# Eight-core macaron block (FFN, attention, FFN): input chunks first on the transfer queue, up weights cast in three blocks

**Profile.** One profiled execution on the slowest core, in us unless ns is written; L12 is line 12 of the kernel. 1 busy time (PEld: TensorE's weight loads), 2 busy tenths in 40 slices (PEclk: granted clock), 3 DMA queues, 4 the chain that ended last, 5 costly groups with the idle time before them and its releaser, 6 DMA issues.

```text
span 101.0 us, 2825 instructions; the slowest of 8 cores (100.0 to 101.0 us)
## 1 busy us (share of the span) xinstructions
PE 96.2 (95%) x1045; PEld 76.6 (76%) x1046; DVE 77.5 (77%) x299; ACT 73.6 (73%) x223; POOL 49.8 (49%) x93
## 2 busy tenths in 40 slices
PE   6987999999999999999999999999999999999990
PEld 2366975545758897898888889889888897877890
DVE  0596567948695899879899979989989989278561
ACT  5145488869998769976976995897697698584430
POOL 5341154265789754970985690393097064522000
PEclk9999999999999999999999999999999999999999
DMA  1988950000000000000000000000000000000003
GB/s 61 160 136 296 332 235 2 3 6 3 0 0 0 6 0 0 6 3 0 0 6 3 0 0 6 0 0 6 3 0 0 6 0 0 6 0 0 0 3 104
DMA packets 2462, 3.52 MB, mean 35 GB/s; under 512 B 400, under 2 KB 1552, under 8 KB 2448
## 3 DMA queue, kind: packets, MB, share of 16 engines
q1 hardware_dynamic: 2448, 3.34, 11.9%
HBM read 3.08 MB, written 0.26 MB: 33 GB/s over the span
## 4 chain that ended last, share of the span: by engine, by line
PE 85%; DMA 6%; DVE 2%; SPq 2%; issue 1%; POOL 1%; ACT 0%; POOLq 0%
PE bank L918 19%; PE bank L850 16%; PE bank L876 12%; DMA wffn_i<-w_ffn 6%; PE bank L743 6%; PE bank L945 5%; PE bank L811 5%; PE bank L745 4%; PE bank L744 4%; PE bank L830 4%; PE bank L771 3%; PE bank L933 2%; PE bank L827 2%; PE bank L1055 2%; PE bank L766 1%
## 5 line engine op out<-in xcount | busy, mean ns | idle before, releaser
L314 POOL TENSOR_SCALAR prob<-prob,rrec 128x128 f32<-128x128 f32 (+2 forms) x64 | 33.3, 533 | 28.1 <-DVE rrec L616 26.4
L407 ACT ACTIVATE prob<-bank,negm 128x128 f32<-128x128 f32 (+2 forms) x64 | 33.3, 538 | 6.2 <-DVE negm L610 6.0
L610 DVE CUSTOM_DVE_ANT_0 bank<-bank,mask 128x128 f32<-128x128 f32 (+2 forms) x64 | 29.6, 515 | 1.5 <-PE bank L850 1.4
L918 PE MATMUL bank<-pt,v 128*64 128x128 f32 (+1 forms) x288 | 19.4, 288 | 0.0
L918 PEld LDWEIGHTS bank<-pt,v 128*64 128x64 f32 x288 | 16.1, 137 | 3.7 <-issue 2.4
L414 ACT ACTIVATE pt<-bank 128x384 f32<-128x384 f32 (+1 forms) x24 | 12.0, 527 | 4.6 <-PE bank L876 4.6
L621 DVE COPY pt<-bank 128x384 f32<-128x384 f32 (+1 forms) x24 | 13.5, 598 | 2.0 <-PE bank L876 1.8
L407 ACT ACTIVATION_READ_ACCUMULATOR prob<-bank,negm 128x1 f32 x64 | 13.8, 216 | 0.0
L876 PEld LDWEIGHTS bank<-ident,prob 64*128 64x128 f32 x320 | 11.1, 139 | 2.6 <-issue 0.9
L876 PE MATMUL bank<-ident,prob 64*128 64x64 f32 x320 | 12.7, 226 | 0.0
L616 DVE RECIPROCAL rrec<-rsum 128x1 f32<-128x1 f32 (+1 forms) x48 | 7.6, 159 | 3.2 <-ACT prob L407 2.7
(11 more groups left out here) (94 smaller groups left out, 175.2 us busy)
## 6 DMA issues: line engine op xcount, KB each, us to landing
wqk<-w_qk SPq DMA_DIRECT2D x4, 256.0 KB, 7.2
wffn_i<-w_ffn SPq DMA_DIRECT2D x3, 192.0 KB, 5.0
wv<-w_v SPq DMA_DIRECT2D x2, 256.0 KB, 7.0
wo<-w_o SPq DMA_DIRECT2D x1, 512.0 KB, 7.6
xres<-x SPq DMA_DIRECT2D x2, 128.0 KB, 3.0
bout<-b_out SPq DMA_DIRECT2D x1, 128.0 KB, 7.2
out<-xres SPq DMA_DIRECT2D x1, 128.0 KB, 2.1
out<-xres SPq DMA_DIRECT2D x2, 64.0 KB, 1.7
```

The lines of the kernel that those rows point to most:

```text
L314: last = pool.tensor_scalar(cols, cols, stat(rrec, s, i, h), 1.0, ALU.mult, ALU.mult)
L407: last = act.activation(prob[h][:, s % SLOTS, cols], b_s[s % SLOTS][h][:, cols], ACT.Exp, bias=stat(negm, s, i, h), scale=-1.0, accum_out= ...
L610: last = dve.tensor_tensor_reduce(tile, tile, mask[:, SEQ - P * (q + 1):], scale=-1.0, scalar=-MASKED, op0=ALU.add, op1=ALU.min, accum_out ...
L918: last = pe.matmul(into[half(h), dst], v_sb[:, g, kt, head * DH:(head + 1) * DH], turned.rearrange("p b q -> p (b q)"), start=start and kt ...
```

**Starting point.**

| what | value |
|---|---|
| time, median of 3 runs | 102.45 us (102.21 to 102.56) |
| the profiled execution: its own time | 102.77 us |
| its span, slowest core (core 6) | 101.0 us |
| spans of cores 0 to 7 | 100.7, 100.8, 100.4, 100.0, 100.1, 100.2, 101.0, 100.1 us |
| granted TensorE clock, all cores | 0.998 to 1.000 of full speed |
| PE busy on core 6 | 96.2 us, 95% of the span |
| DVE, ACT, POOL busy | 77.5, 73.6, 49.8 us |
| chain of waits, whole span | PE 85%, DMA 6%, DVE 2% |
| read from memory | 3.08 MB, nearly all in the first 15 us |

**Reference program.**

```python
# x: (8, 512, 128); FFN: 128 -> 384 -> 128, integer weights; attention: 16 heads of 64, causal
def _L0_ffn_ref(x, w_gate, w_up, w_down):
    wg, wu, wd = (w.astype(x.dtype) * (1.0 / 127.0) for w in (w_gate, w_up, w_down))
    gate = jnp.einsum('bsd,hd->bsh', x, wg)
    up = jnp.einsum('bsd,hd->bsh', x, wu)
    h = jax.nn.silu(gate) * up
    return jnp.einsum('bsh,dh->bsd', h, wd)

x = x + 0.5 * _L0_ffn_ref(_layernorm(x), w_gate, w_up, w_down)
x = x + attention(_layernorm(x), ln_gamma, ln_beta, w_qkv, w_out, b_out)   # its own layernorm inside
x = x + 0.5 * _L0_ffn_ref(_layernorm(x), w_gate, w_up, w_down)
```

**Modification.** It reorders five lists. On the transfer queue both chunks of x go out first, then gate, up and down weights. On ACT the scaling of chunk 1 moves ahead of the first silu. On DVE the centring of chunk 1 moves ahead of `input_lo(0)`, the scaling of chunk 1 ahead of the cast of the up weights, and this cast is cut into three blocks of 128 columns, each of which signals on its own. On PE the turning of chunk 1 moves from behind the three ups of chunk 0 to ahead of them, and each up waits for its own block of weights.

```diff
--- before.py
+++ after.py
@@ -233,8 +233,8 @@
                 sp.dma_start(wv[:, value_cols(g)], block_of(wv_d, g)).then_inc(v_loaded[g], 16)
 
             load_x(0)
+            load_x(1)
             load_ffn(0)
-            load_x(1)
             load_ffn(1)
             load_ffn(2)
             sp.dma_start(vec[:, :], vec_d).then_inc(vectors_loaded, 16)
@@ -373,8 +373,8 @@
             scaled_input(0)
             normed(0)
             input_hi(0)
+            normed(1)
             silu(0, 0)
-            normed(1)
             silu(0, 1)
             silu(0, 2)
             input_hi(1)
@@ -578,11 +578,13 @@
             stats(1)
             moments(1)
             variances(1, FFN_EPS)
+            centred(1)
             input_lo(0)
-            centred(1)
+            normed(1)
             dve.wait_ge(ffn_loaded[1], 16)
-            dve.tensor_copy(wffn[:, HID:2 * HID], wffn_i[:, HID:2 * HID]).then_inc(up_weights_ready, 1)
-            normed(1)
+            for j in range(HJ):
+                cols = slice((HJ + j) * P, (HJ + j + 1) * P)
+                dve.tensor_copy(wffn[:, cols], wffn_i[:, cols]).then_inc(up_weights_ready, 1)
             for j in range(HJ):
                 hidden(0, j)
             input_lo(1)
@@ -784,8 +786,8 @@
                     gate_up(m, 0, j, xT_lo, False, True).then_inc(gates_done, 1)
 
             def up(m, j):
-                if (m, j) == (0, 0):
-                    pe.wait_ge(up_weights_ready, 1)
+                if m == 0:
+                    pe.wait_ge(up_weights_ready, j + 1)
                 gate_up(m, 1, j, xT_hi, True, False)
                 gate_up(m, 1, j, xT_lo, False, True).then_inc(ups_done, 1)
 
@@ -955,10 +957,10 @@
             ffn_input(0)
             warm(5, bank[3], P)
             gates(0)
+            ffn_input(1)
             up(0, 0)
             up(0, 1)
             up(0, 2)
-            ffn_input(1)
             for j in range(HJ):
                 down(0, j)
             gates(1)
```

**After the run.** Run time stayed within half a per cent, up by 0.35%.

The kernel after the change takes 102.59 us (median of 22 runs) against 102.3 us for the kernel before, measured again beside it (22 runs). The ratio is 1.0035, with a 95% interval of 1.002 to 1.005: slower, by 0.29 us in the medians and 0.36 us by the ratio. One run of the 22 on each side was far longer (113.8 and 115.46 us; in the latter four cores were granted 0.83 to 0.88 of the clock), and such runs count in none of the ratios and mean spans of this document.

What follows compares the result with a forecast made beforehand. The prediction took the down weights' landing to bound the slowest core, 6: its down start stays at 9.46 us, sum zero, and gains on other cores count at most a tenth. Forecast 102.4 us, range 101.95 to 102.95 us.

Steps and rivals of the forecast that it cites:

- Where the change acts: Whole kernel: the change acts on the first 9 us; from there PE runs almost without a gap.
- What bounds the slowest core: Core 6: the down weights' cast waits for their transfer until shortly before 8.90 us; down products stay at 9.46 us.
- The sums of the first FFN: First FFN, core 6: products' start near 8.3 us instead of 8.17, earliest possible down near 8.75 us, as before.
- The low part of chunk 0: DVE, first FFN: centring first delays this work, begun at 6.27 us, by some 0.4 us, and the gates with it.
- The cast of the up weights: DVE, first FFN: a cast of 0.36 us, which the scaling of chunk 1 no longer follows but precedes.
- a gain of up to 0.25 us: Core 0, down start at 9.14 us without waiting for weights: up to 0.25 us won, at most a tenth reaching the time.
- What little is gained from an early x chunk 1: DVE, core 6: chunk 1's statistics at 5.39 us followed other work without idle time, so earlier x gains little.
- The way to slower: First FFN: late gate weights and three cast blocks start the down near 9.9 us, time about 102.9 us; slower's chance 0.24.

**Why the prediction was wrong.**

The prediction was 102.4 us, with a half chance of no change beyond 0.3%. The time came out at 102.59 us against 102.3 us, ratio 1.0035 (1.002 to 1.005). The time lay in the range. But the kernel became slower by more than its interval, where no change was forecast; slower by over 0.3% had been given a chance of 0.24.

**The main cause.** The change cuts one cast on VectorE into three, so its list is two instructions longer. One instruction of VectorE comes late, and it is the 60th entry that the trace records of this engine in all four kernels where the delay shows. Before the change it was the readout of the second row maximum of attention, covered by an operation of 0.47 us. After it, it is the readout of the first, 0.48 us behind its operation instead of 0.22 us, and PE then stands 0.39 us instead of 0.15 us for the low part of the attention input. From the statistics behind the first down products to the end (the rest, below) a core takes 90.05 us instead of 89.79 us, mean of eight. Two tiny writes in VectorE's idle time at the start of the old kernel alone bring the same: rest 90.07 us, ratio 1.0037 (1.0007 to 1.0068). The same two writes in front of the whole change take it away: rest 89.79 us, ratio 1.0002 (0.9976 to 1.0027). That the place in the list costs 0.26 us per core is shown. That this is all of the measured loss of 0.36 us (0.2 to 0.5 us by the interval) is not: the time is that of the slowest of eight cores, and how late its transfers land adds to it. With the up weights cast by one instruction, and so with the late entry back where it was and a rest of 89.76 us, the change still took 1.0043 (1.0018 to 1.0068) of the time before.

A page of the Trainium skill, "Runtime: NRT & Kernel Launch", section "Instruction fetch mechanics", says that an engine's instructions are refilled in blocks of 256 and that crossing a block's end is mostly hidden. The traces agree with the period as far as they go: the 316th entry, 256 behind the 60th, is late too where it stands right behind a wait. These are VectorE's lines on core 3, before and then after:

```profile
95.33 1.14 DVE L551 TENSOR_TENSOR h_f<-h_f,bank 128x256 f32<-128x256 f32 x3 [1.38 <-ACT h_f L356]
96.38 0.42 DVE L561 SCALAR_TENSOR_TENSOR xres<-bank,xres 128x256 f32<-128x256 f32 x1
```

```profile
96.01 1.13 DVE L551 TENSOR_TENSOR h_f<-h_f,bank 128x256 f32<-128x256 f32 x3 [1.38 <-ACT h_f L356]
97.18 0.42 DVE L561 SCALAR_TENSOR_TENSOR xres<-bank,xres 128x256 f32<-128x256 f32 x1
```

The addition of the first output chunk (L561), 314th entry before and 316th after, starts 1.17 us behind the start of the three products ahead of it instead of 1.05 us; the next entry makes up for it. Over all eight kernels and their cores it starts 0.42 us behind the wait ahead of it in the three where it is the 316th entry, and 0.30 us in the five where it is the 314th, 317th or 318th. In those five nothing late is to be seen at the 316th. The traces also record when instructions are loaded: on core 3 after the change one packet ("q14 instruction") of 8 KB starts at 18.37 us, 0.60 us behind the late 60th entry (17.77 us), and on all 64 cores profiled, one of 8 KB starts 0.34 to 0.92 us behind the 60th entry. This fits a loading of VectorE's instructions that moves on at the 60th entry; if it is the page's crossing, it was not hidden here, and the measurement decides: 0.26 us on the chain. The packet starts after the late entry, so that entry did not wait for its bytes, and why it is late stays open. That the delay belongs to the place in the list was tested.

**Where the change acts.** The prediction held that it acts on the first 9 us, and that PE runs almost without a gap from there. This is the step that failed. What the change does to the first 9 us was added up; everything behind them was put at nothing, without a reason. The runs showed 0.26 us there: 90.05 us instead of 89.79 us from the statistics behind the first down products to the end.

**What bounds the slowest core.** It held that the cast of the down weights, waiting for its transfer until 8.90 us, sets the start on the slowest core, and that the landing would not move. In the profile after, this cast starts at 7.75 us on core 6 and waits for nothing. That is no proof that the queue's order helps: with the queue's new order alone the ratio was 1.0015 (0.9991 to 1.0039), and the down weights' landing differs by more between executions than between orders: 7.39 to 8.78 us on the cores of before, 6.87 to 7.71 us after, but 7.68 to 8.33 us with the new queue order alone and 7.18 to 8.88 us with the new order in the change with one write in front. One profiled execution, itself 0.5 us above its kernel's median, was taken for the rule.

**The sums of the first FFN.** The first products of `hidden` were put at 8.3 us instead of 8.17 us, the earliest down at 8.75 us, as before. Counted from the first statistics, to take out when x arrived, `hidden` starts after 5.21 us on core 6 (8.53 less 3.32), before it was 5.18 us and the forecast 5.31 us, and the down after 5.78 us (9.10 less 3.32), where the forecast meant 5.76 us (8.75 less 2.99). These sums hold within 0.1 us, in part by luck, as their terms do not. The low part of chunk 0 was to come 0.4 us later; counted in the same way it came 0.23 us later (6.83 less 3.32, against 6.27 less 2.99). The cast of the up weights was kept at 0.36 us; in three blocks it took 0.80 us on seven of the eight cores. On core 0 the forecast was a gain of up to 0.25 us; it was 0.20 us on the clock (9.14 to 8.94 us), of which 0.14 us is an earlier x.

**What little is gained from an early x chunk 1.** It was read from core 6, where VectorE had no idle time ahead of these statistics; on cores 5 and 7 of the same profile it waited 0.51 and 0.39 us for x. For the old lists little was gained all the same: with the new queue alone nothing could be told in the time. Missed was that the new lists need it: with the old queue under them the kernel took 1.0058 (1.0026 to 1.0089) of the time before, and one core stood 0.65 us for x. The mean core lost 0.26 us there ahead of the rest, and with the new queue nothing that can be told (-0.04 and +0.03 us, in the change with two writes and with one in front).

**The way to slower.** It was named as late gate weights, slow casts and a down that starts at 9.9 us. Of this the profile after shows only the slower casts (0.80 us against 0.36 us); the gate weights' cast begins at 5.27 to 5.89 us there, and the down products start at 8.56 to 9.10 us. But in other executions the late gate weights are real. In the four other kernels with the new queue order, the cast of the gate weights began after 6.0 us on 12 of 32 cores, at 6.91 us on the latest, where the down products then began at 9.87 us; in the three with the old order it began at 5.87 us at the latest, on 24 cores. It does not touch the 0.26 us behind the first FFN. Whether it adds to the measured loss, by way of the slowest core, is open: with two writes in front the same lists and queue took 1.0002 (0.9976 to 1.0027).

**What to carry to other kernels.**

An edit that adds or removes instructions on an engine moves every later one, and a delay that is tied to a place in the list moves with it; compare the two traces far behind the edit, entry by entry, and look for a new "issue" gap that stands at the same place on all cores. Where one sits on the chain, a harmless instruction or two in idle time ahead of it may move it onto a wait; one tiny write was wrong here (ratio to before 1.0043), two were right (1.0002). And a stretch that looks short and even in one profile need not be so in the next: 7.38 to 7.53 us here, 7.40 to 8.34 us in another execution of the same work. When the slowest core of a single profile is late because of a transfer, look at the other cores and at the median before calling the transfer the bound.

**What the runs showed of the hardware.**

- The late 60th entry of VectorE costs by where it stands: nothing in the rest of the span where it is the readout of the second maximum or the wait itself (89.76 to 89.81 us), 0.26 us as the first readout (90.04 to 90.07 us), 0.41 us as the first maximum behind a semaphore wait (90.20 us). Waiting there did not hide it: the delay began when the wait was over. It was the same within 0.01 us on all eight cores of a profile.
- The time at which the first x arrived ranged from 2.75 to 3.65 us between cores and executions. With x at 3.65 us (core 4 of the change with the up weights cast in one piece) the first three products of the gates took 0.98 us, against 0.59 us on core 4 of the change, although the granted clock reads 1.00 in this stretch too. They took 0.98 us also on core 4 of the kernel before with the new queue order alone, where x came at 3.47 us and PE had stood idle for 0.55 us; but 0.59 us on core 7 of the kernel before with two writes, with x at 3.49 us and 0.56 us idle. The rows of the first of these cores by windows do not say what slowed it:

```profile
core 4: us, PE busy (x) PEld busy (x) DVE busy (x) ACT busy (x) POOL busy (x), PEclk, DMA share, GB/s
7.00:9.00 2.00, 1.97 (x12) 1.75 (x9) 1.15 (x5) 1.03 (x4) 1.19 (x2) 1.00 0.91 273
```
